# First mixture of experts: weight transfers asked for one at a time, row gathers three pairs ahead, weights one slot higher

**Profile.** The page is one execution under the profiler, slowest core; times in us unless marked ns, Lnnn a source line. Parts: engine busy times, 40 slices in busy tenths (PEclk is TensorE's granted clock), DMA queues, the critical chain, the costliest instruction groups (busy, mean ns, idle before and its releaser), DMA issues.

```text
span 407.3 us, 5792 instructions
## 1 busy us (share of the span) xinstructions
PE 364.8 (90%) x2170; PEld 262.7 (64%) x2170; DVE 160.8 (39%) x466; ACT 99.7 (24%) x227; POOL 115.2 (28%) x104
## 2 busy tenths in 40 slices
PE   8988999999996899888769779999799999999963
PEld 4655777777675778767637446666467777765542
DVE  0369885464210011010364549666832232223222
ACT  1042342351053041232013165432111111111100
POOL 0074301532101133331332926020321333223330
PEclk9999999999999799998998989999989999999988
DMA  7900000508998031230379649468043898885324
GB/s 250 357 27 2 2 0 2 163 0 316 406 402 349 10 52 13 40 49 7 40 242 432 190 139 427 183 251 304 16 162 108 283 335 327 281 282 210 39 31 130
DMA packets 19667, 69.84 MB, mean 171 GB/s; under 512 B 3312, under 2 KB 14128, under 8 KB 16688
## 3 DMA queue, kind: packets, MB, share of 16 engines
q1 hardware_dynamic: 15312, 63.34, 41.5%
q0 software_dynamic: 4320, 6.03, 8.2%
HBM read 62.68 MB, written 6.68 MB: 170 GB/s over the span
## 4 chain that ended last, share of the span: by engine, by line
PE 38%; DMA 14%; issue 11%; DVE 7%; POOL 3%; ACT 2%; SPq 1%; POOLq 0%; DVEq 0%; ACTq 0%
PE psum L925 13%; PE psum L950 8%; DMA sums<-phase_buffers,add_index 5%; PE psum L856 4%; DMA expert_slots<-normalized,gather_index 4%; DMA values<-phase_buffers 2%; PE psum L725 2%; PE psum L937 2%; PE psum L594 2%; POOL expert_slots L445 1%; PE psum L669 1%; PE psum L747 1%; DMA phase_buffers<-values 1%; PE psum L707 1%; PE psum L635 1%
## 5 line engine op out<-in xcount | busy, mean ns | idle before, releaser
L925 PE MATMUL psum<-expert_slots,row_buffers 128*128 128x352 f32 (+1 forms) x240 | 61.3, 463 | 1.2 <-ACT row_buffers L1158 1.2
L925 PEld LDWEIGHTS psum<-expert_slots,row_buffers 128*128 128x128 f32 (+1 forms) x240 | 32.9, 169 | 20.4 <-issue 7.4
L856 PE MATMUL psum<-expert_slots 128*128 128x256 f32 x160 | 38.7, 403 | 1.6 <-issue 1.6
L950 PE MATMUL psum<-expert_slots,phase_buffers 128*128 128x256 f32 (+1 forms) x180 | 36.5, 412 | 1.8 <-DVE phase_buffers L1557 1.8
L516 POOL DMA_INDIRECT out<-phase_buffers,add_index x13 | 20.6, 1583 | 61.3 <-DMA out<-phase_buffers,add_index 45.1
L424 POOL TENSOR_TENSOR expert_slots<-phase_buffers,consts 128x576 f32<-128x576 f32 x24 | 29.1, 1233 | 29.5 <-PE psum L669 22.7
L856 PEld LDWEIGHTS psum<-expert_slots 128*128 128x128 f32 x160 | 32.1, 204 | 7.0 <-issue 2.3
L1536 DVE SCALAR_TENSOR_TENSOR phase_buffers<-psum,slot_weights,expert_slots 128x256 f32<-128x256 f32 x10 | 4.8, 484 | 78.6 <-PE psum L856 76.3
L847 PE MATMUL psum<-expert_slots 128*128 128x256 f32 x160 | 35.2, 379 | 0.0
L847 PEld LDWEIGHTS psum<-expert_slots 128*128 128x128 f32 x160 | 30.3, 190 | 4.1
L950 PEld LDWEIGHTS psum<-expert_slots,phase_buffers 128*128 128x128 f32 (+1 forms) x180 | 26.6, 184 | 8.4 <-DVE phase_buffers L1557 2.3
(11 more groups left out here) (193 smaller groups left out, 523.7 us busy)
## 6 DMA issues: line engine op xcount, KB each, us to landing
expert_slots<-in_experts SPq DMA_DIRECT2D x17, 2176.0 KB, 9.3
expert_slots<-in_experts SPq DMA_DIRECT2D x5, 2180.0 KB, 19.7
expert_slots<-in_experts SPq DMA_DIRECT2D x1, 2048.0 KB, 9.3
expert_slots<-in_patches SPq DMA_DIRECT2D x6, 288.0 KB, 4.4
phase_buffers<-values SPq DMA_DIRECT2D x12, 144.0 KB
normalized<-xln SPq DMA_DIRECT2D x8, 128.0 KB, 5.7
out<-h SPq DMA_DIRECT2D x8, 128.0 KB, 4.1
expert_slots<-in_tok_w SPq DMA_DIRECT2D x6, 128.0 KB, 4.8
```

The source lines that it names most:

```text
L856: last = mm(PS[:, 4 + j, 0:D], hT[d % 2][:, f, j * P:(j + 1) * P], double(d, 2048 + f * D, D), start=(f == 0), stop=(f == 7))
L925: last = mm(PS[rows, bank, 0:seg], xbT[par][:, c, rows], slot(i, part * 2 * HID[1] + c * HID[1] + s * seg, seg), start=(c == 0), stop=(c = ...
L950: last = mm(y[rows, :], actT[:, f * P + rows.start:f * P + rows.stop], slot(i, base + f * D, D), start=(f == 0), stop=(f == FCH[1] - 1))
```

**Timings so far.**

| | before |
|---|---|
| measured time, median of 3 (range) | 406.92 us (406.42 to 410.14) |
| the profiled execution's own time | 409.0 us |
| its span | 407.3 us |
| PE busy / DVE / ACT / POOL | 90% / 39% / 24% / 28% of the span |
| mean granted TensorE clock | 0.967 |
| DMA from 105 to 118 us: busy share, rate | 1.00, 413 GB/s |
| DMA from 118 to 135 us | 0.80, 303 GB/s |
| DMA from 151 to 167 us | 0.20, 33 GB/s |
| granted clock, 118 to 135 us / 151 to 167 us | 0.88 / 1.00 |
| one expert's weights | 2180 KB (first mixture), 2176 KB (second) |

**Task.**

```python
h = tokens(x) @ W_tok                                  # 576 tokens of 256
h = h + attention0(layernorm(h))
x = layernorm(h)                                       # first mixture: 8 experts, 2 per token
h1 = einsum('th,efh->etf', x, Wu) + bu                 # 256 -> 1024
y  = einsum('etf,ehf->eth', gelu(h1), Wd) + bd         # 1024 -> 256
shared = (gelu(x @ sWu.T + sbu) @ sWd.T + sbd) * 0.1
h = h + einsum('te,eth->th', w, y) + shared            # w: two sigmoid scores, normalised
h = h + attention1(layernorm(h))
return h + mixture1(layernorm(h))                      # 9 experts, silu-gated
```

**Patch.** SyncE asks for the weights of double 0 when the routing is known, for double 1 once the rows of double 0 are turned, for double 2 after the store of the running sum, and for doubles 3 and 4 and experts 0 and 1 of the second mixture each when the first block of an earlier double has gone through `down`. GpSimd issues three gathers before it waits for the running sum, and in the loop gathers for d + 3 instead of d + 2. The weights lie one slot higher, so that slots 0 and 1 are free for the two experts, and the gelu outputs `hT` move by 64 columns.

```diff
--- before.py
+++ after.py
@@ -157,7 +157,7 @@
 
         shT = dims(R1[:, 0:8 * TOK], 8, TOK)
         sbd = R1[:, 4608:4864]
-        hT = [dims(slot(7, 2048 * i, 2048), 8, PAIR) for i in range(2)]
+        hT = [dims(slot(7, 64 + 2048 * i, 2048), 8, PAIR) for i in range(2)]
         xb0 = [slot(8, D * i, D) for i in range(4)]
         xbT0 = [dims(slot(8, 1024 + 512 * i, 512), 2, PAIR) for i in range(2)]
         bdw = [slot(8, 2048 + D * i, D) for i in range(2)]
@@ -229,7 +229,7 @@
         s_hot, s_last, s_out = sem("s_hot"), sem("s_last"), sem("s_out")
 
         def double(d, off, n):
-            at = SLOT + d % SURE * SLOT0 + off
+            at = 2 * SLOT + d % SURE * SLOT0 + off
             return W[:, at:at + n]
 
         def load_double(eng, d, loaded):
@@ -349,14 +349,21 @@
                     sp.dma_start(a["xn"][L][t * P:t * P + ROWS[t], :], xln[0:ROWS[t], t, :]).then_inc(s_xn[L], 16)
                 if L == 0:
                     sp.wait_ge(s_slots[0], 1)
-                    for d in range(SURE):
-                        load_double(sp, d, in_double[d])
+                    load_double(sp, 0, in_double[0])
+                    sp.wait_ge(s_xtr[0], 1)
+                    load_double(sp, 1, in_double[1])
                 sp.wait_ge(*((s_ve[4], NT) if L else (s_shev, NT)))
                 for t in range(NT):
                     sp.dma_start(a["sums"][L][t * P:t * P + ROWS[t], :], h[0:ROWS[t], t, :]).then_inc(s_acc[L], 16)
                 if L == 0:
                     sp.dma_start(abias[:, :], a["attn_bias1"]).then_inc(in_attn[1], 16)
-                    load_expert(0)
+                    for d in range(2, SURE):
+                        if d > 2:
+                            sp.wait_ge(s_down[0], 2 * d - 5)
+                        load_double(sp, d, in_double[d])
+                    for s in range(2):
+                        sp.wait_ge(s_down[0], 2 * (SURE + s) - 5)
+                        load_expert(s)
 
             rows(0)
             sp.wait_ge(s_added, 1)
@@ -364,7 +371,6 @@
                 sp.dma_start(h[0:ROWS[t], t, :], a["sums"][0][t * P:t * P + ROWS[t], :]).then_inc(s_back[t], 16)
 
             sp.wait_ge(s_last, 1)
-            load_expert(1)
             load_expert(2)
             load_expert(3)
 
@@ -464,13 +470,16 @@
                 g.wait_ge(s_index[0], 1)
                 gather(0)
                 gather(1)
+                gather(2)
                 g.wait_ge(s_index[0], 2)
                 g.wait_ge(s_acc[0], 16 * NT)
                 used = blocks_used(0, g, SURE, DOUBLES)
                 for d in range(SURE - 1):
-                    gather(d + 2)
-                    if d == SURE - 2:
+                    if d < SURE - 2:
+                        gather(d + 3)
+                    else:
                         with g.If_cmp(used, SURE, 'IS_GT'):
+                            gather(SURE + 1)
                             weights(SURE)
                     add(2 * d)
                     add(2 * d + 1)
@@ -481,8 +490,9 @@
                         return
                     with g.If_cmp(used, d + 1, 'IS_GT'):
                         if d + 2 < DOUBLES:
-                            gather(d + 2)
                             with g.If_cmp(used, d + 2, 'IS_GT'):
+                                if d + 3 < DOUBLES:
+                                    gather(d + 3)
                                 weights(d + 2)
                         add(2 * d)
                         add(2 * d + 1)
```

**Effect.** Change in run time: -4.1%.

| | before | after |
|---|---|---|
| measured time beside each other, median (range) | 408.53 us (406.42 to 410.52) | 391.64 us (391.17 to 393.0) |
| span of the profiled execution | 407.3 us | 389.6 us |
| mean granted TensorE clock | 0.967 | 0.984 |
| granted clock, 118 to 135 us / 151 to 167 us | 0.88 / 1.00 | 1.00 / 1.00 |
| DMA busy share and rate, 105 to 118 us | 1.00, 413 GB/s | 0.59, 177 GB/s |

The ratio after to before is 0.9593 (95% interval 0.9527 to 0.9659): 16.9 us faster. The kernel before was timed again beside the new one, so its median differs from the 406.92 us given earlier. The bytes moved are the same (69.84 MB); the weight traffic has moved from one block of time into the whole mixture.

A forecast was written before the change was run, and what follows sets the result against it. TensorE was taken as nearly the limit in the first mixture, held up once per double by gathered rows. Terms 13.5 - 3 + 4.5 = 15 us gave 392 us, range 386 to 399 us.

The forecast's parts named there:

- The first term: First mixture: with gathers three ahead, TensorE's waits at `turn_rows` vanish and the clock stays up, about 13.5 us gained.
- the 3.04 us wait: Last of TensorE's four `turn_rows` waits, first mixture: slower clock expected behind it too, both slowdowns about 3 us.
- The assumption that the spaced transfers come early enough: First mixture: each weight transfer, 2180 KB in 5.3 us, is requested more than that ahead of its `up`.
- The tail of the mixture: Last doubles' adds follow one another; expert 1's transfer, starting beside the first, may hold it up: 3 us taken off.
- The second attention: Store of `values` has two expert transfers ahead instead of three, 5.3 us less to drain: 4.5 us credited.
- The rival: First mixture: transfers stretch both adds over 5.3 us, delaying `down` about 4 us in four doubles: 409 us; no separate chance.

**Why the prediction was right.**

The forecast was 392 us: 13.5 us gained where TensorE waits for gathered rows, 3 lost at the end of the mixture, 4.5 gained in the second attention. Measured were 391.64 us against 408.53 before, a ratio of 0.9593 (0.9527 to 0.9659). That the time came out within half a microsecond is partly luck: the sum took 15 us from a median of 406.92, and the gain beside the kernel before was 16.9.

**The main cause** is that the gathers no longer stand behind the adds on GpSimd. Before, TensorE stood idle 10.7 us at the turning of doubles 2 to 5, and ran slower behind two of the four waits: the `down` of double 0 took 8.38 us and that of double 3 8.76, against 7.07 elsewhere. With the gathers three ahead alone, all else as before, all four waits were gone, every `down` before the last took 7.07 us, and the kernel took 392.97 us (0.9636, interval 0.9577 to 0.9694). So this one part gives what the whole change gives, within the intervals. With the transfers spaced and the slots moved as well, but expert 1 asked for late, it took 392.32 us: the spacing adds nothing that shows.

**The first term, waits and slow clock, 13.5 us:** 14.6 us in the run with the gathers alone, by the start of the last add, counted from the request for the weights. The forecast had guessed that the 3.04 us wait would also cost clock. It did in the profile of before (8.76 against 7.07 us, 1.7; granted clock 0.50 from 185.5 to 188.9 us), but this was partly luck: with one gather moved, a wait of 3.18 us at the same place left the clock at 1.00 and `down` at 7.07. That wait of about 3 us, moreover, was for rows that were never used. The mixture ran five doubles, 0 to 4 (160 rows of `up` in the trace, 32 for each), but the kernel turns the rows of double 5 before it asks whether there is one. About 8.5 us of the term come from issuing one gather, that of double 2, before the wait for the running sum (399.1 us with only that moved), the other 6.1 from the third place ahead in the loop.

**The assumption that the spaced transfers come early enough** held, but closely for one. A transfer was taken to last 5.3 us, by the rate of several together; asked for one at a time the five landed 8.1 to 10.8 us after their request. Double 1's, the slowest, is the one wait for weights, 0.52 us.

**The tail of the mixture, where the last adds follow one another, taken as 3 us lost:** 5.0 us. With expert 1's transfer put back to the end of the mixture the last add started at 185.15 us instead of 190.11. The term named only the add beside that transfer, which was indeed stretched, to 8.45 us from 4.5; but the last add waited for VectorE and so for TensorE. TensorE stopped twice in the last `down`, 5.7 us together instead of 2.4 with expert 1 late, and at the lower clock behind the second stop the rest of that `down` took 7.35 us instead of 5.66. These two differences, 3.3 and 1.7 us, make the 5.0. The stretched add was hardly shorter: with a following add of 4.5 us, as elsewhere, it would have held the last add to about 189.5 us, an estimate, so without the stops about 4.4 us would still have been lost.

The trace shows no semaphore that ended these stops, and the second lies between two matmuls of one accumulation. They follow the branch into the last step. In the three traces with gathers ahead or moved but expert 1 asked for late they sum to 1.8 to 2.4 us, before to 1.6, and in the two with expert 1's transfer beside them to 5.7 and 5.4. In those three traces the first stop, 0.7 to 0.8 us, is put down to VectorE, but the result that `down` needs from it was ready over 3 us earlier. The Trainium skill, "Runtime: NRT & Kernel Launch", section "Instruction fetch mechanics", says that a taken branch to a target outside the loaded window makes the engine fetch it by DMA and wait. The traces agree: the DMA queue that the page of the profile calls `instruction` (q8) moves one 16 KB packet for each of the two stops, and in all six traces TensorE goes on 1.55 to 1.58 us after the end of the first packet and 1.25 to 1.55 after that of the second. Beside expert 1's transfer the first packet ended 1.0 and 1.7 us after TensorE had run out of matmuls, in the other four 0.7 to 1.2 us before. The records do not say for which engine a packet is, so the fetch rests on this timing, and no run isolates how the transfer delays it.

**The second attention, 4.5 us credited:** 4.1 us: with expert 1's transfer put back to the end of the mixture it took 31.40 us from the reload of the sums to the first pair's probabilities, and 27.29 with the early request; 3.6 us of this are left at the end of the last pair's (59.24 against 55.63). The mechanism is as forecast: with two expert transfers ahead of it the store of `values` landed in 2.3 us (median) instead of 8.4 before, left the chain, and projections, scores and softmax became the limit. Set against the tail, asking for expert 1 early is worth about nothing: 391.64 us with it and 392.32 without, intervals of the ratios overlapping.

**What the sum left out.** The first `up` begins at 113.04 us instead of 114.58, because the rows of doubles 0 and 1 no longer land behind five weight transfers; about half of it is lost again at the wait for double 1's weights. Counted from the request for the weights, the second attention's probabilities end 16.3 us sooner. By stages, the sums are ready to be read back 14.9 us sooner with everything but expert 1's early request (96.11 against 110.98 us); that request then loses 5.0 and gains 3.6. The other 2.8 us lie in the second attention, between the kernel before and the one with expert 1 asked for late, which both have three expert transfers ahead of `values` (61.99 and 59.24 us). That was not forecast. The granted clock behind the reload of `values` was 0.86 before (229 to 241 us) and 1.00 with expert 1 late (214 to 223.5 us); why is not shown. The rest of the 17.7 us by which the profiled spans differ lies at the start of the second mixture, where before one `down` ran in 4.46 us (granted clock 0.63) and after in 2.86 (1.00).

**The rival** was that each weight transfer stretches both adds of a double by more than the 5.3 us it lasts, so that the adds hold up VectorE and `down`, for 409 us. (Its price, about 4 us in each of four doubles on top of 392, adds up to 408.) Its condition was met only in part. A transfer starts with the first add of each pair, and from this add to the next it was 8.45 to 11.0 us instead of 4.5 to 5.0, 3.9 to 6.1 us more and over 5.3 in one of the four; the second adds were not stretched. The Trainium skill, "DMA: Bandwidth & Descriptors", section "Queues, rings and completion order", says that each DMA engine takes its queues in turn, a packet at a time. The trace agrees in that the first add's packets moved from 137.5 to 140.7 us, among the transfer's (133.4 to 140.4 us); yet in all four pairs the add ended only after the transfer, by 0.3 to 0.5 us. The price was not paid: in the new kernel's profile VectorE never waited for an add before scaling a block (all 69.8 us of its idle time there ended by TensorE), since a double of 14.25 us of TensorE work has room for one stretched add. Where the gathers stand behind the adds there is no such room: with the transfers spaced but the gathers two ahead, TensorE waited 6.0 to 7.0 us at each of three doubles, its clock fell at each wait, and the kernel took 419.65 us, 1.0319 of before (1.0231 to 1.0407). So spacing the transfers does harm by itself and is harmless only with the deeper gathers.

**What to carry to other kernels.**

Where one in-order queue issues both the loads that feed the next step and stores that wait for each other, put each load ahead of the stores by a whole step of the bounding engine; count the waits at the consumer, and the slower clock that came behind most of the long ones, as the price of not doing so. Spreading bulk transfers over a stage puts them beside small serial transfers that had the DMA engines to themselves: look first whether those are on the chain. A transfer moved from a place where it was waited for to a place where another chain ends may only trade one wait for the other, here 3.6 to 4.1 us gained for 5.0 lost.

**What I had not expected of the hardware.**

- The stops of TensorE in the last `down` after a branch, 1.6 us in all before and 5.7 us beside a 2.2 MB weight transfer, with a 16 KB packet of the DMA queue `instruction` ending 1.3 to 1.6 us ahead of the end of each stop.
- How much a wait of 6 us costs behind itself: in the run with the transfers spaced and the gathers two ahead the granted clock averaged 0.83 to 0.90 over the doubles, `turn_rows` took 1.12 us instead of 0.60 to 0.66, and `down` up to 9.03 us instead of 7.07. The matmuls behind such a wait run at the lower of the clock's two levels, 1.2 GHz instead of 2.4 (granted clock 0.50 from 148.7 to 151.0 us and from 170.7 to 173.0), before it rises again. Shorter waits were not alike: behind 3.04 us the clock fell to 0.50, behind 3.18 us in another kernel it stayed at 1.00.
